# A two-layer transformer block on eight cores: weight casts spread over more steps, q and k of layer 2 turned by transposing DMAs

**Trace summary.** The page is one execution under the profiler, slowest core; times in us unless marked ns, Lnnn a source line. Parts: engine busy times, 40 slices in busy tenths (PEclk is TensorE's granted clock), DMA queues, the critical chain, the costliest instruction groups (busy, mean ns, idle before and its releaser), DMA issues.

```text
span 3089.1 us, 47346 instructions; the slowest of 8 cores (3077.9 to 3089.1 us)
## 1 busy us (share of the span) xinstructions
PE 2964.0 (96%) x15403; PEld 1378.2 (45%) x15403; DVE 1488.2 (48%) x2505; ACT 1521.0 (49%) x2151; POOL 426.2 (14%) x550
## 2 busy tenths in 40 slices
PE   4699999999999999999999999999999999999996
PEld 1244444444444444444444444444444444455553
DVE  4445545454545453544445443535454544216776
ACT  4445454545445453534353535354444535127777
POOL 4030302021111203020202020201111110000000
PEclk8699999999999999999999999999999999999998
DMA  7997665758493947534343433333434342744653
GB/s 175 175 211 202 183 193 150 176 167 199 139 219 118 196 152 159 182 110 164 109 151 110 155 110 125 137 136 124 140 107 157 109 159 83 239 118 136 166 155 117
DMA packets 152476, 471.93 MB, mean 153 GB/s; under 512 B 47280, under 2 KB 55600, under 8 KB 144432
## 3 DMA queue, kind: packets, MB, share of 16 engines
q1 hardware_dynamic: 136016, 404.48, 40.0%
q0 software_dynamic: 12192, 49.75, 11.2%
q10 hardware_dynamic: 4032, 14.68, 1.5%
HBM read 467.81 MB, written 72.35 MB: 175 GB/s over the span
## 4 chain that ended last, share of the span: by engine, by line
PE 89%; DMA 6%; issue 2%; DVE 1%; ACT 1%; POOL 0%; SPq 0%; DVEq 0%; ACTq 0%; POOLq 0%
PE ps L788 36%; PE ps L901 20%; PE ps L816 10%; PE ps L881 5%; PE ps L1021 3%; PE ps L914 3%; PE ps L1030 3%; PE ps L862 3%; DMA w1sl<-w1s 2%; DMA w1s<-w1sl 1%; DMA W<-wqks 1%; PE ps L1062 1%; PE ps L1048 1%; PE ps L999 1%; DMA p1x<-x 1%
## 5 line engine op out<-in xcount | busy, mean ns | idle before, releaser
L788 PE MATMUL ps<-h2n,w1sl 128*128 128x512 bf16 x5472 | 1234.5, 379 | 18.8 <-DMA w1sl<-w1s 9.8
L788 PEld LDWEIGHTS ps<-h2n,w1sl 128*128 128x128 bf16 x5472 | 527.7, 98 | 629.0 <-issue 25.4
L901 PE MATMUL ps<-ffn,w2sl 128*128 128x512 bf16 x2816 | 654.6, 380 | 2.7 <-DMA w2sl<-w 2.7
L1370 DVE SCALAR_TENSOR_TENSOR ffn<-ps,c_cols,gel 128x512 bf16<-128x512 f32 x336 | 252.2, 751 | 669.7 <-PE ps L788 484.8
L1157 ACT ACTIVATE gel<-ps,c_cols 128x512 bf16<-128x512 f32 x336 | 230.7, 687 | 439.9 <-PE ps L788 438.7
L901 PEld LDWEIGHTS ps<-ffn,w2sl 128*128 128x128 bf16 x2816 | 267.2, 98 | 326.9 <-issue 29.6
L1177 ACT ACTIVATE pT<-ps,negm 128x1024 bf16<-128x1024 f32 (+3 forms) x312 | 317.9, 1077 | 18.0 <-PE ps L862 17.5
L696 POOL TENSOR_TENSOR t<-qc,tab 128x512 f32<-128x512 bf16 x128 | 162.8, 1272 | 877.3 <-ACT qc L1080 686.3
L1077 ACT ACTIVATE sqb<-ps 128x512 bf16<-128x512 f32 x128 | 76.3, 596 | 271.5 <-PE ps L816 271.5
L816 PE MATMUL ps<-W,yl 128*128 128x512 bf16 x752 | 196.4, 384 | 4.7 <-DMA W<-wqks 3.4
L816 PE MATMUL ps<-W,yh 128*128 128x512 bf16 x752 | 195.6, 383 | 0.0
(11 more groups left out here) (162 smaller groups left out, 2807.9 us busy)
## 6 DMA issues: line engine op xcount, KB each, us to landing
w1sl<-w1s SPq DMA_DIRECT2D x337, 512.0 KB, 4.5
w2sl<-w2s SPq DMA_DIRECT2D x120, 704.0 KB, 5.0
W<-wqks SPq DMA_DIRECT2D x45, 1024.0 KB, 9.0
x<-x SPq DMA_DIRECT2D x32, 512.0 KB, 3.6
out<-x SPq DMA_DIRECT2D x32, 512.0 KB, 3.1
w1s<-w POOLq DMA_DIRECT2D x29, 512.0 KB, 15.2
xr<-x ACTq DMA_DIRECT2D x24, 512.0 KB, 6.3
tab<-tabs SPq DMA_DIRECT2D x16, 512.0 KB, 6.3
```

The costliest lines, as they stand in the source:

```text
L788: mm = pe.matmul(out=PS[:, 2 * (k % 2) + ga, :], lhsT=w1sl[K % 4][:, kc, ga * 128:(ga + 1) * 128], rhs=h2n[:, kc, :], start=(kc == 0), sto ...
L901: mm = pe.matmul(out=PS[:, c % 2, :], lhsT=w2sl[C % 3][:, fk, :], rhs=ffn[:, fk, :], start=(fk == 0), stop=(fk == PAIRS - 1))
L1370: dve.scalar_tensor_tensor(out=ffn[:, k, :], in0=PS[:, 2 * (k % 2) + 1, :], scalar=b1_c(s // NW, 1, k), in1=gel[k % 2][:], op0=ALU.add, op ...
```

**Timings so far.**

| what | before |
|---|---|
| time, median of 3 runs | 3106.65 us (3100.86 to 3130.88) |
| profiled execution: its own time / span of its slowest core | 3092.09 / 3089.1 us |
| TensorE busy, whole span | 2964.0 us (96%) |
| TensorE busy, 1345 to 2600 us (in layer 2) | 1254.01 of 1255.00 us, granted clock 1.00 |
| DMA engines' busy share, 720 to 1345 us (layer 1) | 0.60 to 0.65 |
| DMA engines' busy share, 1345 to 2600 us | 0.38 |
| VectorE / ScalarE / GpSimd busy, 1345 to 2600 us | 568.69 / 583.06 / 177.73 us |
| a w1 slice (512 KB), issue to landing, median | 4.5 us |
| a cast of W_qkv (512 KB), issue to landing, median | 14.6 us |

**Task.**

```python
def _layer(x, wqkv, qs, ksc, wo, lg, lb, w1, b1, w2, b2):
    h = shift_token(x)
    q, k, v = jnp.split(h @ wqkv, 3, axis=-1)          # 8 heads of 64
    q, k, v = (to_heads(q), to_heads(k), to_heads(v))
    q = l2norm(q) * qs
    k = l2norm(k) * ksc
    q, k = rotary_xpos(q, k)
    o = local_attention(q, k, v)                       # windows of 512, and the one before
    x = x + o.transpose(0, 2, 1, 3).reshape(b, n, INNER) @ wo
    h = shift_token(x)
    h = (h - mu) / jnp.sqrt(var + 1e-05) * lg + lb
    a, g = jnp.split(h @ w1 + b1, 2, axis=-1)          # 1024 -> 2 x 2730
    return x + (a * jax.nn.gelu(g, approximate=False)) @ w2 + b2

xn = _layernorm(x)
s = attn(xn, W_qkv, b_qkv, ln_w, ln_b)                 # band of 256, no softmax, then layer norm
f = xn
for l in range(2):                                     # the two layers
    f = _layer(f, wqkv[l], q_scale[l], k_scale[l], wo[l], ...)
x = x + s * silu(f)
```

**Change tried.** The casts into DRAM go out six a step over steps 2 to 7 (36 casts, all of layer 2's weights), and the twelve of the last stretch go out two a step over steps 8 to 13. Before, all 48 went out eight a step over steps 2 to 7. In layer 2 the four identity matmuls and the VectorE copy of each q or k tile are gone; SyncE issues a transposing DMA from `qn` into `qT` or `kT` in their place, between its loads of w1. `qn` has four buffers in layer 2, two in layer 1.

```diff
-CAST_AT = (1, 4, 6, 9, 12, 14, 17, 20)
+CAST_AT = (1, 5, 9, 12, 16, 20)
+CASTW_AT = (5, 15)
...
+    qn = [at(f"qn{i}", [128, 512], BF16, R1 + 4096 + 1024 * i if i < 2
+             else o + 70912 + 1024 * (i - 2)) for i in range(4)]
...
+    def sp_tq(sp, n, k):
+        if not NW <= n < NSTEP or k not in MUL_AT:
+            return
+        i = MUL_AT[k]
+        t0 = (i % 4) * 128
+        if i == 0:
+            sp.wait_ge(pe_s, CB[n])
+        sp.wait_ge(v_qn, n * 8 + i + 1)
+        sp.dma_start_transpose(out=(qT if i < 4 else kT[n % 2])[:, :, t0:t0 + 128], in_=qn[i % 4][:]
+                               ).then_inc(d_tq[i % 4], 16)
...
                     for k in range(0 if s == 0 else 4, 10):
                         sp_w1s(sp, s, k)
+                        sp_tq(sp, n, k - 3)
                     sp_W(sp, n, 2)
                     for k in range(10, 12):
                         sp_w1s(sp, s, k)
+                        sp_tq(sp, n, k - 3)
...
                 for k in range(12 if n < NSTEP else PAIRS, PAIRS):
                     sp_w1s(sp, s, k)
+                    sp_tq(sp, n, k - 3)
...
                 if 2 <= n < NW and k in CAST_AT:
-                    pool_cast(pl, (n - 2) * 8 + CAST_AT.index(k))
+                    pool_cast(pl, (n - 2) * 6 + CAST_AT.index(k))
+                if NW <= n < NW + 6 and k in CASTW_AT:
+                    pool_cast(pl, NC_L1 + (n - NW) * 2 + CASTW_AT.index(k))
...
         if j == 0:
-            pe.wait_ge(v_tr, n * 8 + 8)
+            if n < NW:
+                pe.wait_ge(v_tr, n * 8 + 8)
+            else:
+                for i in range(4):
+                    pe.wait_ge(d_tq[i], 32 * (n - NW + 1))
...
-                    if k in TR_AT:
+                    if n < NW and k in TR_AT:
                         pe_tr(pe, n, TR_AT[k])
...
-            if I >= 2:
+            nq = 2 if n < NW else 4
+            if n > NW or n == NW and i >= 4:
+                dve.wait_ge(d_tq[i % 4], 16 * ((I - 8 * NW) // 4))
+            elif I >= 2 and i < 2 or n < NW and i >= 2:
                 dve.wait_ge(pe_t, I - 1)
-            dve.tensor_tensor(out=qn[i % 2][:].rearrange("p (h d) -> p h d", d=DH),
+            dve.tensor_tensor(out=qn[i % nq][:].rearrange("p (h d) -> p h d", d=DH),
...
-        if k in TR_AT:
+        if n < NW and k in TR_AT:
```

More of the change, by code:

```diff
@@ L310, in build_program @@
     sqb = [at(f"sqb{i}", [128, 512], BF16, R1 + 2048 + 1024 * i) for i in range(2)]
-    qn = [at(f"qn{i}", [128, 512], BF16, R1 + 4096 + 1024 * i) for i in range(2)]
     t1 = at("t1", [128, 512], F32, R1 + 6144)
@@ L325, in build_program @@
     w1sl = [at(f"w1sl{i}", [128, 8, 256], BF16, o + 32768 + 4096 * i) for i in range(4)]
+    qn = [at(f"qn{i}", [128, 512], BF16, R1 + 4096 + 1024 * i if i < 2
+             else o + 70912 + 1024 * (i - 2)) for i in range(4)]
+    assert base + o + 72960 <= nc.sbuf_usable_end
     w2sl = [at(f"w2sl{i}", [128, PAIRS, 128], BF16, o + (49152, 54784, 65280)[i])
@@ L393, in build_program @@
     d_cq = sem("d_cq")
+    d_tq = [sem(f"d_tq{i}") for i in range(4)]
     d_c1 = sem("d_c1")
@@ L1184, in act_den @@
             act.wait_ge(v_o, n * 8 + 2 * p)
-        else:
-            act.wait_ge(pe_t, n * 8 + 8)
+        elif n < NW:
+            act.wait_ge(pe_t, n * 8 + 8)
+        else:
+            for i in range(4):
+                act.wait_ge(d_tq[i], 32 * (n - NW + 1))
         act.activation(out=rl[0:64, :], in_=PS[64:128, 2, :], func=AF.Ln).then_inc(a_dn, 1)
@@ L1441, in dve_o @@
         if p == 0:
-            dve.wait_ge(pe_t, n * 8 + 8)
+            dve.wait_ge(p_t2, n * 16 + 16)
         for hh in range(2):
```

**Outcome.** Change in run time: -0.98%.

The kernel with the change took 3074.89 us (median of six runs, 3072.46 us the lowest). Run beside the kernel before, the ratio is 0.9902, 95% interval 0.9873 to 0.9931: about 30 us less, in the direction of the forecast and inside its range. The profiled executions are closer together, 3092.09 before and 3073.57 us after. When it was run again beside the experiments its medians were lower, 3094.87 us of 16 runs and 3093.14 us of 15. Against these the kernel with the change is about 20 us faster, not 30.

What follows compares the result with a forecast made beforehand. The prediction took TensorE to bound layer 2, busy 1254.01 of 1255.00 us. It summed 3106.65 - 14.7 - 6 = about 3086 us and predicted 3087 us, range 3068 to 3110 us.

Steps and rivals of the forecast that it cites:

- TensorE bounds layer 2: Layer 2: 64 groups of four transposing matmuls leave TensorE's stream at 0.23 us each, 14.7 us saved.
- The twelve casts moved to layer 2 cost nothing: Layer 2: the twelve moved casts meet DMA engines busy 0.38 of the time and should cost nothing.
- The transposing DMAs stay off the path: Layer 2: each of 64 holds the next w1 load back perhaps 2 us; it has over 10 us, needs 4.5.
- The way to a slower kernel: A w1 slice 1 us late behind each of 64 transposing DMAs, 64 us, about 3150 us; slower by over 1%: 0.08.
- The casts give back 6 us: Layer 1: six casts a step, not eight, return 6 us of TensorE's 13.2 us of waits for w1 and W.
- the forecast 20.7 us: Whole kernel: the predicted saving, 14.7 us from the transposes in layer 2 and 6 us from the casts in layer 1.
- the cast term: Layer 1: the estimated 6 us back from fewer casts a step competing with the weight loads.

Runs made afterwards that it cites:

- the packed casts: The kernel before with its eight casts a step in steps 2 to 7 each put behind one of the eight rotations; 1.0057 (1.0035 to 1.0079).
- the kernel with spread casts: The kernel before, same casts in the same steps, but GpSimd waits for TensorE's w1 products before each of the last four; 0.9957 (0.9939 to 0.9975).

**Why the prediction was right on the transposes and too low on the casts alone.**

**The main cause of the outcome** is two gains of like size. With the casts alone the kernel took 0.9958 of the time before, 13 us less; with the transposing DMAs alone 0.9955, 14 us less. Together 0.9902. In the traces the two show in different places: layer 2 took 10.9 us less, the last stretch of its q and k tiles another 1.7 us, and steps 5 to 7 of layer 1, where the casts had held up TensorE, 7.1 us less. (A step's time is taken here from its first rotation on GpSimd to that of the next step.)

*TensorE bounds layer 2, and each group of four short matmuls costs it 0.23 us, 14.7 us in all.* Right. With the transposing DMAs alone, seven stretches of layer 2 fell from 1130.1 to 1117.3 us, 12.8 us for 56 tiles, which is 0.229 us a tile, and the rest of the kernel, with the other 8 tiles, by 1.7 us: 14.5 us in all. That is the step between two starts, 0.23 us; the busy time of a group, 0.39 us, would have made it 25 us. Since TensorE was never idle there, what left its queue left the time.

*The twelve casts moved to layer 2 cost nothing.* Right for the casts by themselves: layer 2 took 1130.1 us with them and without them. Together with the transposing DMAs they cost 1.9 us at the median core, as waits for w2 slices (4.0 us on one core). A stretch that each of two additions leaves untouched need not bear both.

*The transposing DMAs stay off the path.* Right. In layer 2 a w1 slice landed after 4.5 us where it took 3.6, a turned tile after 3.4 us where the last stretch had 2.6 us, and TensorE waited for no turned tile. The way to a slower kernel, a w1 slice 1 us late behind each of the 64, did not come about: the w1 waits of TensorE in layer 2 were 0.7 us at most on any core.

*The casts give back 6 us, an estimate out of 13.2 us of waits.* Taken alone this term was mis-sized: with only the casts changed the kernel took 13 us less (9 to 17 by the interval). In the whole change less of it is seen, 7.1 us in steps 5 to 7 less 1.9 us in layer 2. Three readings were off.

First, which waits belonged to it. The 3.4 us for W came before 200 us, in step 1, and the first cast leaves in step 2; after the change that wait was 5.9 us on the slowest core. Only the 9.8 us for w1 slices counted.

Second, a wait is not all that a late slice costs. On core 1 of the kernel before, steps 5 and 6 took 342.1 us. Two steps without a loss take 328.4 us, so 13.7 us were lost; the waits listed for that stretch add up to 10.8 us (9.4 for w1 slices, 1.4 for VectorE). A part of the rest is the clock. Behind a wait of 2.80 us the granted clock was 0.59 for 2.80 us, and eight matmuls took 2.87 us in place of 1.73 us.

Third, the mechanism. The prediction read "eight a step, now six" as a rate of casts. The casts were no even rate: GpSimd has no wait behind its eighth rotation, so the last four casts of a step left within 2.11 us. In step 5 these were the four big w2 casts. The last of them landed after 35.0 us, with the DMA engines' busy share at 1.01 meanwhile, and w1 slices fell due. With the same eight casts a step and only a wait on TensorE's progress before each of the last four, the kernel took 0.9957 of the time before, and step 5 fell from 173.3 to 164.2 us: as much as the changed casts alone brought. With all eight leaving behind the eight rotations, the w2 casts 4 to 9 us apart, it took 1.0057. With the twelve casts of the last stretch moved to layer 2 and the burst left, 0.998, and step 5 stayed at 171.6 us. So the number of casts in a step was not what cost; how closely they followed one another was. The number under way at once is not the whole of it, as the packed casts cost 10 us in step 5 with three under way at most, and four w1 casts in a burst cost nothing in steps 3 and 4. The change helped since it made bursts of three out of bursts of four, and left step 5 with w1 casts only (164.2 us). The w2 casts went to steps 6 and 7, and six of them in step 7 made that step 3.3 us longer than before. Spreading the last four of each step avoids this: steps 5 to 7 then took 492.5 us, against 497.6 us with the change.

The Trainium skill's page "DMA: Bandwidth & Descriptors" says, in the section Issuing engines are not separate DMA queues, that DMAs from SyncE, ScalarE and GpSimd run on the same 16 engines and interleave there. The trace agrees: casts of GpSimd's queue delayed w1 loads of SyncE's queue, and the share of all 16 engines was 1.01.

What stays open: the timed gain of the whole, 30 us, is more than the 18.5 us between the two profiled executions. The forecast of 3087 us started from 3106.65 us, the kernel before in its first three runs. In 31 later runs, on two chips, its medians were 3094.87 and 3093.14 us (which chip the first runs had is not on record), and against these the gain is about 20 us, close to the 18.5 us and to the forecast 20.7 us. So the 12 us between forecast and measurement can come from the high start as well as from the cast term, and no trace of an execution near 3106.65 us was taken to tell. Good agreement of the sum, if it is one, has luck in it: the casts alone gave more than their 6 us, and the two parts together less than their sum in the traces. Also open is why a burst of four w1 casts costs nothing in steps 3 and 4 and 5 us in step 5 behind four w2 casts. That a queue still full of the w2 casts is the reason was not tried.

**What to carry to other kernels.**

Where TensorE is never idle, price an instruction that leaves it by the distance between its start and the next one's, not by its busy time, and look for DMA engines with room to do its work. A list of slots in the code says when an instruction may be issued, not when it is: read the issue times of background DMAs in the timeline, and where several leave together let their engine wait for the progress of the bounding engine before each. Where a change moves such DMAs, look at the steps that receive them too. When two additions share a DMA budget, try them together, as each alone may show nothing.

**What the runs showed of the hardware that was not expected.**

- A DMA share near 1 need not cost anything. In the kernel with spread casts it was 0.94 and 1.00 over 25 and 23 us with TensorE busy 47.58 us of the 48 (core 0); in the kernel before 1.01 and 0.99 with TensorE busy 42.89 us (core 1).
- A transposing DMA of a 128x512 bf16 tile held SyncE's queue for 1.18 us (up to 2.32 us), against 0.32 us for a w1 slice four times its size (up to 1.88 us), medians of layer 2.
- Behind a wait of TensorE of 2.80 us the granted clock was 0.59 for 2.80 us; behind the next one, of 1.85 us, 24 matmuls of 512 columns took 5.18 us, 0.216 us each, the pace of full clock.
